# Block attention residual norm on one core: VectorE adds p to the first four tiles, and the order on TensorE around the first group changes

## The chip, the cores and the metric

The kernel runs on one core of a Trainium2 chip. The metric is the device time of one execution in microseconds. Five engines work side by side, each through its own queue in program order, and wait for each other by semaphores: TensorE (PE in the profile, with PEld for its weight loads), VectorE (DVE), ScalarE (ACT), GpSimd (POOL) and SyncE (SP), which here only issues transfers.

## The reference, cut to what matters

For each of 4 batches, x is 1024 rows (S) of 1024 numbers (H). The rows are cut into 8 blocks, summed, multiplied by Wk, normed and scored against a query; a softmax over the 8 scores weighs the block sums, and Wo turns the result into one row p of the batch. p is added to every row, the row is normalised over H, and x is added again:

```python
block_repr = inputs.reshape(B, n_blocks, block_size, H).sum(axis=2)
keys = jnp.einsum('bnh,kh->bnk', block_repr, Wk)
keys = keys / rms(keys) * rms_weight
attn = jax.nn.softmax(jnp.einsum('bnh,h->bn', keys, q), axis=-1)
attended = jnp.einsum('bn,bnh->bh', attn, block_repr)
x1 = inputs + jnp.einsum('bsh,kh->bsk', broadcast(attended), Wo)     # p
out = (x1 - mean(x1)) / jnp.sqrt(var(x1) + EPS) * ln_gamma + ln_beta
return inputs + out
```

## The kernel before, in words

All of x (16 MB) lies in one SBUF tensor X of 32 tiles, 8 to a batch, each 128 rows by 1024 numbers; `t` counts tiles over all batches, and `(b, j)` is batch and tile in it. Tiles 16 to 31 of X are also the room in which Wk and Wo are staged: Wo lies in batch 3's room (tiles 24 to 31) until TensorE has transposed it, and only then are batch 3's halves loaded by SyncE (`load_x(3, 0)`, `load_x(3, 1)`, L211). After the loads SyncE's queue holds the stores, two tiles each, as tiles become final (L235).

**Each batch has a chain that gives its p.** TensorE sums the blocks (`sums`, L673, four parts), ScalarE copies the sums (`r_copy`, L344), TensorE transposes them (`sums_t`, L683), VectorE copies (`rt_copy`, L506), TensorE multiplies by Wk and Wo (`keys` and `values`, L692, four parts each), ScalarE squares the keys (`kk_sum`, L355), VectorE scores them (`score`, L510), TensorE folds the scores (`rows`, L710, L711), VectorE and ScalarE work out the softmax in short steps (`row_a`, L524; `key_rms`, L360, L362; `row_b`, L530 to L542; `softmax_exp`, L366; `row_c`, L547, L551), ScalarE copies the values (`v_copy`, L348), TensorE spreads the weights (`attn_col`, L715), VectorE copies them (`col_a`, L556, L557), TensorE forms p (`p_rows`, L727, L731), and ScalarE copies p from PSUM into SBUF (`p_copy`, L371). For batch 0 p is formed in the PSUM tensor psA, for the others in psB. `p_rows` of batches 1 and 2 waits for the next batch's `r_copy`, as both use psB.

**Each tile has statistics.** ScalarE sums its rows (`rowsum`, L337). GpSimd adds p to the tile into one of two buffers x2 (`add_p`, L279), and waits before it for the square two tiles back. ScalarE squares that with the mean taken off and keeps the row sums (`square`, L385). After every four tiles ScalarE takes a first reciprocal root (`first_rstd`, L393, L395) and GpSimd works out the scale and shift of the four tiles in ten short steps (`stats`, L290 to L313). These go to TensorE, which transposes them (`stat_rows`, L749, L752), VectorE copies them (`lt_copy`, L588), and then TensorE forms for each tile the factors in psA (`a_tile`, L761) and the terms in psC (`c_tile`, L761); VectorE multiplies the tile by the first (`mult`, L592) and adds the second (`add`, L597).

**The order is written out by hand.** Each engine has a loop over the 32 tiles. TensorE and VectorE have two *places* for each tile, and the steps of the chains of batches 1, 2 and 3 stand at fixed places behind starts of -10, 4 and 20 (tables `START`, `TE`, `VE`); ScalarE has tables that say after which tile's square a step comes:

```python
R_AT = {1: 0, 2: 4, 3: 13}
P_AT = {1: 6, 2: 14, 3: 22}
NO_SUM, TWO_SUMS = (0, 4), (8, 8)
```

In ScalarE's loop a tile's turn is: square; after every fourth, `first_rstd`; the chain's steps due at t (`r_copy`, `kk_sum`, `key_rms`, `softmax_exp` with `v_copy`, `p_copy`, in this order); then no, one or two row sums of tiles further on, as `NO_SUM` and `TWO_SUMS` say. Three row sums of batch 1 stand ahead of the loop. GpSimd adds tiles 0 to 3, works out the statistics of group 0, and from then on those of a group follow the add of the tile behind the group (t = 8, 12, ...).

In front of its loop TensorE does the keys of batch 1, its values in two parts, `rows(1)`, the other two parts, `stat_rows(0, 0)` and three of the four sums of batch 2; the fourth comes at place 0. VectorE does `row_a(1)`, `row_b(1)`, `row_c(1)` and then `lt_copy(0, 0)`. In the loop, TensorE's tile t is: `a_tile(t)`, every fourth tile `stat_rows` of the next group, the steps of place 2t, `c_tile(t - 1)`, the steps of place 2t + 1. `attn_col(1)` is at place 1, `p_rows(1)` at place 2 and `sums_t(2)` at place 3.

Of the kernel before, what the change touches and what calls it, by code (L numbers as in the profile page):

```python
# [6 lines left out]
ALU = mybir.AluOpType  # L7
# [8 lines left out]
def bass_block_attention_residual_norm_kernel(  # L16
# [21 lines left out]
    B, S, H = x.shape  # L38
# [19 lines left out]
    with ExitStack() as ctx:  # L58
# [109 lines left out]
        rowsum_done = sem("rowsum_done")  # L168
        x2_done = sem("x2_done")
        sq_done = sem("sq_done")  # L170
        r0_step = sem("r0_step")
# [7 lines left out]

        N_CONST = 2  # L180
        ROW_STEPS = 16
        STAT_STEPS = 10
# [7 lines left out]
        VE = dict(rt_copy=-1, score=6, row_a=7, row_b=8, row_c=9, col_a=10, col_b=15, rc_copy=18)  # L190
        R_AT = {1: 0, 2: 4, 3: 13}
        KK_AT = {1: 3, 2: 10, 3: 18}
        RMS_AT = {1: 3, 2: 11, 3: 20}
        EXP_AT = {1: 3, 2: 13, 3: 20}
        P_AT = {1: 6, 2: 14, 3: 22}
        NO_SUM, TWO_SUMS = (0, 4), (8, 8)

        block = ctx.enter_context(nc.Block())

        def x_tile(b, j, lo=0, n=H):  # L200
            return X[:, bass.ds((b * NT + j) * H + lo, n)]


        @block.sync
        def _(sp):
# [24 lines left out]
            sp.wait_ge(w_psum, 4 * HC)  # L230
            load_x(3, 0)
            load_x(3, 1)
            with sp.Fori(0, B * NT // 2 - 1) as i:
# [10 lines left out]
        def _(pool):  # L244
# [31 lines left out]
            def add_p(t):  # L276
                if t >= 2:
                    pool.wait_ge(sq_done, t - 1)
                pool.tensor_tensor(x2[:, t % 2, :], X[:, t * H:(t + 1) * H],  # L279
                                   Pb[:, (t // NT % 2) * H:(t // NT % 2 + 1) * H], ALU.add).then_inc(x2_done, 1)  # L280
# [34 lines left out]

            for t in range(B * NT):
                if t % NT == 0:
                    pool.wait_ge(p_ready, t // NT + 1)
                add_p(t)
                if t == G - 1:  # L320
                    stats(0)
                if t > G and t % G == 0:
                    stats(t // G - 1)
# [4 lines left out]
        def _(act):  # L328
# [22 lines left out]
            def kk_sum(b):  # L351
                act.wait_ge(k_done, b + 1)
                if b >= 2:
                    act.wait_ge(x2_done, (b - 1) * NT)
                act.activation(Pb[:, bass.ds((b % 2) * H, QK)], psB[:, 0:QK], ACT.Square,  # L355
                               accum_out=st[:, 1:2]).then_inc(kk_summed, 1)
# [26 lines left out]
            def square(b, j):  # L383
                act.wait_ge(x2_done, b * NT + j + 1)
                act.activation(x2[:, j % 2, :], x2[:, j % 2, :], ACT.Square,  # L385
                               bias=negmu[:, bass.ds(b * NT + j, 1)],
# [37 lines left out]
            neg_mu(0)  # L424
            rowsum(1, 2)
            summed = NT + 3
            for t in range(B * NT):
# [25 lines left out]
        def _(dve):  # L453
# [130 lines left out]
            def lt_copy(b, g):  # L584
# [3 lines left out]
                dve.tensor_copy(LT[:, g, :], ps6h[0:K3, 0:G * P]).then_inc(lt_ready, 1)  # L588

            def mult(b, j):  # L590
                dve.wait_ge(a_ready, b * NT + j + 1)
# [27 lines left out]
            col_a(0)  # L619
            col_b(0)  # L620
            rt_copy(1)
            rc_copy(0)
# [21 lines left out]

            for place in range(START[1], 0):
                chain_steps(place)
            lt_copy(0, 0)
            for t in range(B * NT):
# [12 lines left out]
        def _(pe):  # L661
# [175 lines left out]
            for part in range(4):  # L837
                keys(1, part)
            values(1, 0)
            values(1, 1)  # L840
            rows(1)
            values(1, 2)
            values(1, 3)
            stat_rows(0, 0)
            for part in range(3):
                sums(2, part)

            def chain_steps(place):
                for c in range(1, B):
# [10 lines left out]
                    if k == TE["attn"]:  # L860
                        attn_col(c)
                    if c == 1 and place == 0:
                        sums(2, 3)
                    if c == 2 and 0 <= k - TE["sums"] < 4:
# [41 lines left out]
```

## Time and profile before

| | |
|---|---|
| median of 3 runs | 177.11 us (176.95 to 177.21) |
| the profiled execution | 177.01 us, span 175.3 us |
| PE busy | 145.1 us, 83% of the span |
| DVE busy | 114.7 us, 65% |
| ACT busy | 101.1 us, 58% |
| POOL busy | 95.6 us, 55% |
| mean granted clock of TensorE | 0.802 of full speed |

The span is what the profiler sees of the execution, from its first to its last instruction. The rest of the execution's own time lies around it. No engine is busy all the time, so the busy shares name no bound; the chain of waits and the order of time do. Times within the profile are counted from the start of the span.

### The profile page before, as it was taken

What the parts mean: (1) busy time and instruction counts of PE and PEld (TensorE: products, weight loads), DVE (VectorE), ACT (ScalarE), POOL (GpSimd) and SP (SyncE); (2) the same over time, 40 slices, a digit from 0 to 9 for tenths busy, and PEclk for the clock granted to TensorE, in tenths of its full rate; (3) what the DMA queues carried; (4) which work ended last, traced back from release to release, by engine and by line L of the source; (5) the groups of instructions that cost most, each with busy time, mean ns of one, the idle gap of its engine ahead of it and who ended that gap; (6) DMA issues with size and microseconds to landing.
All of it is one profiled execution on the core that took longest, in us unless ns stands there. A gap on an engine that the chain in (4) does not pass through costs nothing.

```text
span 175.3 us, 3353 instructions
## 1 busy us (share of the span) xinstructions
PE 145.1 (83%) x1249; PEld 63.1 (36%) x1249; DVE 114.7 (65%) x191; ACT 101.1 (58%) x209; POOL 95.6 (55%) x134
## 2 busy tenths in 40 slices
PE   3896998998989796999999799973979588878860
PEld 1233897986335422442323442421413001111100
DVE  0340745473220466677959899989489899998972
ACT  2094864445789369999695987968081562510000
POOL 7200000000496798899896589989079989740000
PEclk9999999999699997599999789996555555555555
DMA  3999999999999970060614235516032554345556
GB/s 151 407 417 413 409 407 409 408 410 405 406 409 405 408 306 2 4 241 0 239 78 165 103 140 239 201 44 239 0 147 112 222 210 199 152 196 203 239 225 253
DMA packets 10831, 42.17 MB, mean 241 GB/s; under 512 B 552, under 2 KB 576, under 8 KB 10816
## 3 DMA queue, kind: packets, MB, share of 16 engines
q1 hardware_dynamic: 10816, 41.96, 60.0%
q8 instruction: 10, 0.16, 0.4%
q14 instruction: 5, 0.04, 0.1%
HBM read 25.18 MB, written 16.78 MB: 239 GB/s over the span
## 4 chain that ended last, share of the span: by engine, by line
POOL 30%; PE 26%; DMA 11%; ACT 10%; issue 10%; DVE 6%; SPq 4%; POOLq 0%; DVEq 0%; ACTq 0%
POOL x L279 23%; DMA X<-in_L_cond_Wo_dram 11%; PE psB L692 8%; PE psC L761 5%; DVE X L597 5%; PE psB L673 4%; ACT x L385 4%; SPq L224 3%; ACT rowjunk L337 2%; PE psA L782 2%; PE psC L782 2%; ACT Pb L371 1%; PE psA L761 1%; PE ps L749 1%; PE psA L727 1%
## 5 line engine op out<-in xcount | busy, mean ns | idle before, releaser
L279 POOL TENSOR_TENSOR x<-X,Pb 128x1024 f32<-128x1024 f32 x32 | 74.9, 2368 | 49.3 <-ACT Pb L371 49.3
L385 ACT ACTIVATE x<-x,negmu 128x1024 f32<-128x1024 f32 x32 | 36.6, 1144 | 16.3 <-POOL x L279 16.0
L597 DVE TENSOR_TENSOR X<-X,psC 128x1024 f32<-128x1024 f32 x32 | 39.0, 1218 | 8.8 <-PE psC L761 7.9
L592 DVE TENSOR_TENSOR X<-X,psA 128x1024 f32<-128x1024 f32 x32 | 38.9, 1215 | 2.6 <-PE psA L761 2.5
L337 ACT ACTIVATE rowjunk<-X 128x1024 bf16<-128x1024 f32 x32 | 33.6, 1050 | 7.5 <-DMA X<-in_x_dram 7.2
L761 PE MATMUL psC<-ROWS,LT 96*128 96x512 bf16 x64 | 27.8, 529 | 9.9 <-DVE X L597 9.9
L761 PE MATMUL psA<-ROWS,LT 96*128 96x512 bf16 x64 | 26.9, 515 | 2.4 <-DVE LT L588 0.8
L673 PE MATMUL psB<-X,ones 128*32 128x512 f32 x128 | 17.0, 646 | 1.6 <-DMA X<-in_x_dram 1.6
L692 PE MATMUL psB<-WkT,rT 128*32 128x256 f32 (+1 forms) x320 | 17.2, 352 | 0.0
L692 PE MATMUL psB<-WoT,rT 128*32 128x256 f32 (+1 forms) x320 | 16.3, 339 | 0.0
L761 PEld LDWEIGHTS psC<-ROWS,LT 96*128 96x128 bf16 x64 | 4.7, 109 | 28.3 <-issue 27.9
L761 PEld LDWEIGHTS psA<-ROWS,LT 96*128 96x128 bf16 x64 | 4.8, 107 | 21.5 <-issue 16.1
L692 PEld LDWEIGHTS psB<-WkT,rT 128*32 128x32 f32 x320 | 9.4, 112 | 5.5 <-issue 2.6
L692 PEld LDWEIGHTS psB<-WoT,rT 128*32 128x32 f32 x320 | 9.5, 109 | 4.7 <-issue 2.7
L782 PE MATMUL psA<-identF,X 128*128 128x128 f32 x64 | 8.6, 277 | 1.2 <-DMA X<-in_L_cond_Wo_dram 0.7
L793 PE MATMUL psC<-ROWS 96*128 96x512 bf16 x22 | 7.0, 483 | 2.9 <-POOL ROWS L248 2.9
L506 DVE COPY rT<-psB 128x128 f32<-128x128 f32 x8 | 1.9, 285 | 10.5 <-PE psB L683 10.5
L605 DVE COPY WoT<-psC 128x512 f32<-128x512 f32 x8 | 5.2, 686 | 4.8 <-PE psC L782 4.8
L782 PE MATMUL psC<-identF,X 128*128 128x128 f32 x64 | 8.3, 273 | 0.0
L605 DVE COPY WkT<-psC 128x512 f32<-128x512 f32 x8 | 5.2, 685 | 4.2 <-PE psC L782 4.1
L782 PEld LDWEIGHTS psA<-identF,X 128*128 128x128 f32 x64 | 6.9, 140 | 2.2 <-DMA X<-in_L_cond_Wo_dram 1.0
L782 PEld LDWEIGHTS psC<-identF,X 128*128 128x128 f32 x64 | 7.2, 140 | 0.0
(115 smaller groups left out, 143.3 us busy)
## 6 DMA issues: line engine op xcount, KB each, us to landing
X<-in_x_dram SPq DMA_DIRECT2D x8, 2048.0 KB, 23.5
out_dram<-X SPq DMA_DIRECT2D x15, 1024.0 KB, 4.0
X<-in_L_cond_Wk_dram SPq DMA_DIRECT2D x4, 1024.0 KB, 16.2
X<-in_L_cond_Wo_dram SPq DMA_DIRECT2D x4, 1024.0 KB, 20.2
out_dram<-X SPq DMA_DIRECT2D x2, 512.0 KB, 2.8
x<-in_L_cond_ln_gamma_dram SPq DMA_DIRECT2D x1, 4.0 KB
x<-in_L_cond_ln_beta_dram SPq DMA_DIRECT2D x1, 4.0 KB
x<-in_cond_dram SPq DMA_DIRECT2D x1, 4.0 KB
```

What stands on the lines that cost most here:

```text
L224: sp.dma_start(stage(at)[:, k0:k0 + 3:2, :], dram[:, k0:k0 + 3:2, :]).then_inc(landed[m], 16)
L279: pool.tensor_tensor(x2[:, t % 2, :], X[:, t * H:(t + 1) * H], Pb[:, (t // NT % 2) * H:(t // NT % 2 + 1) * H], ALU.add).then_inc(x2_done, 1)
L337: act.activation(rowjunk[:, :], x_tile(b, j), ACT.Copy, scale=-1.0 / H, accum_out=negx[:, bass.ds(b * NT + j, 1)]).then_inc(rowsum_done, 1)
L385: act.activation(x2[:, j % 2, :], x2[:, j % 2, :], ACT.Square, bias=negmu[:, bass.ds(b * NT + j, 1)], accum_out=sqs[:, bass.ds(b * NT + j, ...
L592: dve.tensor_tensor(x_tile(b, j), x_tile(b, j), psA[:, :], ALU.mult).then_inc(mult_done, 1)
L597: dve.tensor_tensor(x_tile(b, j), x_tile(b, j), psC[:, :], ALU.add).then_inc(final_done, 1)
L605: dve.tensor_copy(WT[:, 4 * h:4 * h + 4, k * P:(k + 1) * P], psC[:, h * HALF:(h + 1) * HALF].rearrange("p (c k) -> p c k", c=4)).then_inc( ...
L673: last = mm(psB[32 * q:32 * q + 32, 0:HALF], ones[:, 3 - i:35 - i], X[:, at:at + HALF], start=(i == 0), stop=(i == NT // 2 - 1))
L692: last = mm(psB[32 * q:32 * q + 32, at + lo:at + lo + n], rT[:, c, :], WT[:, c, k:k + n], start=(c == 0), stop=(c == HC - 1))
L761: last = mm(ps[:, f * HALF:(f + 1) * HALF], LT[:, j // G, (j % G) * P:(j % G + 1) * P], ROWS[0:K3, at + f * HALF:at + (f + 1) * HALF], sta ...
L782: last = nc.tensor.transpose(ps[:, c * P:(c + 1) * P], X[:, at:at + P], identF[:, :])
L793: mm(psC[:, 0:HALF], ROWS[0:K3, 0:P], ROWS[0:K3, 0:HALF], start=True, stop=True)
```

## The change

VectorE gets a function `head_add`, four times, behind `col_b(0)`: it adds p, read from psA where TensorE left it, to tiles 0 to 3 of x and writes the result into tiles 28 to 31 of X. ScalarE squares these four in place there, and not from x2. GpSimd's adds begin with tile 4, and its statistics of group 0 stand behind the add of tile 5. SyncE issues the load of batch 3's last four tiles only when four squares are done.

On TensorE `rows(1)` moves ahead of the second part of batch 1's values, `stat_rows(0, 0)` moves ahead of the third part, and the four sums of batch 2 move behind the first `a_tile`: two at place 0 and two at place 1, behind `attn_col(1)`. On VectorE `lt_copy(0, 0)` moves ahead of `row_b(1)`. On ScalarE `r_copy(1)` comes after square 1 and not square 0; one row sum of the three ahead of the loop goes, none are made at t = 0 to 3, two at t = 4, 5 and 8.

```diff
--- before.py
+++ after.py
@@ -167,6 +167,7 @@
         nmu_step = sem("nmu_step")
         rowsum_done = sem("rowsum_done")
         x2_done = sem("x2_done")
+        y0_done = sem("y0_done")
         sq_done = sem("sq_done")
         r0_step = sem("r0_step")
         stat_step = sem("stat_step")
@@ -178,6 +179,7 @@
         final_done = sem("final_done")
 
         N_CONST = 2
+        HEAD = 4
         ROW_STEPS = 16
         STAT_STEPS = 10
 
@@ -188,17 +190,20 @@
         START = {1: -10, 2: 4, 3: 20}
         TE = dict(sums_t=-1, keys=1, values=6, rows=8, sums=8, attn=11, p_rows=12, c_rows=17)
         VE = dict(rt_copy=-1, score=6, row_a=7, row_b=8, row_c=9, col_a=10, col_b=15, rc_copy=18)
-        R_AT = {1: 0, 2: 4, 3: 13}
+        R_AT = {1: 1, 2: 4, 3: 13}
         KK_AT = {1: 3, 2: 10, 3: 18}
         RMS_AT = {1: 3, 2: 11, 3: 20}
         EXP_AT = {1: 3, 2: 13, 3: 20}
         P_AT = {1: 6, 2: 14, 3: 22}
-        NO_SUM, TWO_SUMS = (0, 4), (8, 8)
+        NO_SUM, TWO_SUMS = (0, 1, 2, 3), (4, 5, 8)
 
         block = ctx.enter_context(nc.Block())
 
         def x_tile(b, j, lo=0, n=H):
             return X[:, bass.ds((b * NT + j) * H + lo, n)]
+
+        def head_tile(j):
+            return X[:, (B * NT - HEAD + j) * H:(B * NT - HEAD + j + 1) * H]
 
 
         @block.sync
@@ -229,6 +234,7 @@
             load_x(2, 1)
             sp.wait_ge(w_psum, 4 * HC)
             load_x(3, 0)
+            sp.wait_ge(sq_done, HEAD)
             load_x(3, 1)
             with sp.Fori(0, B * NT // 2 - 1) as i:
                 sp.wait_ge(final_done, 2 * i + 2)
@@ -274,7 +280,7 @@
             pool.memset(fence[:, :], 0.0).then_inc(consts_done, 1)
 
             def add_p(t):
-                if t >= 2:
+                if t >= HEAD + 2:
                     pool.wait_ge(sq_done, t - 1)
                 pool.tensor_tensor(x2[:, t % 2, :], X[:, t * H:(t + 1) * H],
                                    Pb[:, (t // NT % 2) * H:(t // NT % 2 + 1) * H], ALU.add).then_inc(x2_done, 1)
@@ -313,13 +319,14 @@
                 done(pool.tensor_tensor(part(2), rep(RMd[:, :, :]), part(1), ALU.subtract))
 
 
-            for t in range(B * NT):
+            pool.wait_ge(p_ready, 1)
+            for t in range(HEAD, B * NT):
                 if t % NT == 0:
                     pool.wait_ge(p_ready, t // NT + 1)
                 add_p(t)
-                if t == G - 1:
+                if t == HEAD + 1:
                     stats(0)
-                if t > G and t % G == 0:
+                if t > G and t % G == 0 and t > HEAD + 1:
                     stats(t // G - 1)
             stats(B * NT // G - 1)
 
@@ -351,7 +358,7 @@
             def kk_sum(b):
                 act.wait_ge(k_done, b + 1)
                 if b >= 2:
-                    act.wait_ge(x2_done, (b - 1) * NT)
+                    act.wait_ge(x2_done, (b - 1) * NT - HEAD)
                 act.activation(Pb[:, bass.ds((b % 2) * H, QK)], psB[:, 0:QK], ACT.Square,
                                accum_out=st[:, 1:2]).then_inc(kk_summed, 1)
 
@@ -381,8 +388,13 @@
                 act.wait_ge(nmu_step, 2 * b + 2)
 
             def square(b, j):
-                act.wait_ge(x2_done, b * NT + j + 1)
-                act.activation(x2[:, j % 2, :], x2[:, j % 2, :], ACT.Square,
+                if b * NT + j < HEAD:
+                    act.wait_ge(y0_done, j + 1)
+                    y = head_tile(j)
+                else:
+                    act.wait_ge(x2_done, b * NT + j + 1 - HEAD)
+                    y = x2[:, j % 2, :]
+                act.activation(y, y, ACT.Square,
                                bias=negmu[:, bass.ds(b * NT + j, 1)],
                                accum_out=sqs[:, bass.ds(b * NT + j, 1)]).then_inc(sq_done, 1)
 
@@ -422,8 +434,7 @@
             rowsum(1, 1)
             p_copy(0)
             neg_mu(0)
-            rowsum(1, 2)
-            summed = NT + 3
+            summed = NT + 2
             for t in range(B * NT):
                 b, j = divmod(t, NT)
                 if t and j == 0:
@@ -587,6 +598,11 @@
                     dve.wait_ge(c_ready, (b - 1) * NT + (g + 1) * G)
                 dve.tensor_copy(LT[:, g, :], ps6h[0:K3, 0:G * P]).then_inc(lt_ready, 1)
 
+            def head_add(j):
+                dve.wait_ge(p_ready, 1)
+                dve.wait_ge(w_psum, 4 * HC)
+                dve.tensor_tensor(head_tile(j), x_tile(0, j), psA[:, :], ALU.add).then_inc(y0_done, 1)
+
             def mult(b, j):
                 dve.wait_ge(a_ready, b * NT + j + 1)
                 dve.tensor_tensor(x_tile(b, j), x_tile(b, j), psA[:, :], ALU.mult).then_inc(mult_done, 1)
@@ -618,6 +634,8 @@
             row_c(0)
             col_a(0)
             col_b(0)
+            for j in range(HEAD):
+                head_add(j)
             rt_copy(1)
             rc_copy(0)
             score(1)
@@ -642,9 +660,10 @@
                     if k == VE["rc_copy"]:
                         rc_copy(c, place // 2)
 
-            for place in range(START[1], 0):
+            row_a(1)
+            lt_copy(0, 0)
+            for place in range(START[1] + VE["row_b"], 0):
                 chain_steps(place)
-            lt_copy(0, 0)
             for t in range(B * NT):
                 b, j = divmod(t, NT)
                 mult(b, j)
@@ -837,13 +856,11 @@
             for part in range(4):
                 keys(1, part)
             values(1, 0)
+            rows(1)
             values(1, 1)
-            rows(1)
+            stat_rows(0, 0)
             values(1, 2)
             values(1, 3)
-            stat_rows(0, 0)
-            for part in range(3):
-                sums(2, part)
 
             def chain_steps(place):
                 for c in range(1, B):
@@ -859,8 +876,9 @@
                             values(c, k - TE["values"])
                     if k == TE["attn"]:
                         attn_col(c)
-                    if c == 1 and place == 0:
-                        sums(2, 3)
+                    if c == 1 and place < 2:
+                        sums(2, 2 * place)
+                        sums(2, 2 * place + 1)
                     if c == 2 and 0 <= k - TE["sums"] < 4:
                         sums(3, k - TE["sums"])
                     if k == TE["p_rows"]:
```

## Rows read from the trace of the kernel before

**Rows 1.** The page's part 4, chain of waits: shares of the span by engine

```profile
POOL 30%; PE 26%; DMA 11%; ACT 10%; issue 10%; DVE 6%; SPq 4%; POOLq 0%; DVEq 0%; ACTq 0%
```

**Rows 2.** Chain in order of time, 64 to 76 us: start, us, what

```profile
64.12 1.04 PE psB L673 x8
65.19 0.60 ACT RB L344
...
66.91 1.04 ACT rowjunk L337 x2
...
69.08 1.00 ACT Pb L371 x2
...
71.12 1.14 ACT x L385 x2
...
75.44 0.24 POOL SM L313
```

**Rows 3.** Timeline, 46 to 66 us: start, us, engine, line, operation, count, [idle before]

```profile
46.15 9.37 POOL L279 TENSOR_TENSOR x<-X,Pb 128x1024 f32<-128x1024 f32 x4 [40.15 <-ACT Pb L371]
...
49.92 0.60 ACT L344 ACTIVATE RB<-psB 128x512 f32<-128x512 f32 x1
...
51.80 3.66 PE L692 MATMUL psB<-WkT,rT 128*32 128x256 f32 x64
...
57.27 0.37 ACT L355 ACTIVATE Pb<-psB 128x256 f32<-128x256 f32 x1
57.45 0.19 POOL L290 TENSOR_SCALAR var<-sqs 128x4 f32<-128x4 f32 x1 [1.93 <-ACT r L395]
...
58.30 0.19 PE L710 MATMUL ps<-fold,st 128*1 128x32 f32 x1 [1.11 <-DVE psB L510]
...
59.28 0.19 DVE L530 SCALAR_TENSOR_TENSOR ps<-ps,ROWS 1x8 f32<-1x8 f32 x1 [0.47 <-ACT ROWS L362]
...
60.27 0.40 PE L749 MATMUL ps<-identB,SM 128*32 128x128 bf16 x8
...
60.80 2.78 PE L673 MATMUL psB<-X,ones 128*32 128x512 f32 x24
...
61.06 0.39 ACT L348 ACTIVATE Pb<-psB 128x256 f32<-128x256 f32 x1
...
61.26 1.32 DVE L551 TENSOR_SCALAR ROWS<-ROWS 1x32 f32<-1x32 f32 x1
...
62.57 1.15 ACT L385 ACTIVATE x<-x,negmu 128x1024 f32<-128x1024 f32 x1
...
64.16 1.22 DVE L592 TENSOR_TENSOR X<-X,psA 128x1024 f32<-128x1024 f32 x1 [1.13 <-PE psA L761]
...
65.05 0.48 PE L715 MATMUL ps<-ROWS 1*128 1x128 f32 x2
```

**Rows 4.** Timeline, 118 to 131 us, and the four executions of line 551

```profile
118.18 4.67 POOL L279 TENSOR_TENSOR x<-X,Pb 128x1024 f32<-128x1024 f32 x2
...
118.24 2.33 DVE L551 TENSOR_SCALAR ROWS<-ROWS 1x32 f32<-1x32 f32 x1
...
126.76 1.02 ACT L371 ACTIVATE Pb<-psB 128x1024 f32<-128x1024 f32 x1 [4.73 <-PE ps L731]
...
129.36 0.21 ACT L395 ACTIVATE r<-r 128x4 f32<-128x4 f32 x1
...
130.40 0.19 POOL L290 TENSOR_SCALAR var<-sqs 128x4 f32<-128x4 f32 x1
...
L551 DVE TENSOR_SCALAR ROWS<-ROWS x4: 240/926/2334, 40.9 to 118.2; 1x32 f32<-1x32 f32 x4
```

**Rows 5.** Busy time and clock of one stretch; TensorE's keys just after it

```profile
core 0: us, PE busy (x) PEld busy (x) DVE busy (x) ACT busy (x) POOL busy (x), PEclk, DMA share, GB/s
...
68.00:70.00 2.00, 0.77 (x3) 0.04 (x2) 1.19 (x1) 2.00 (x5) 1.51 (x1) 0.54 0.00 0
...
72.95 1.94 PE L692 MATMUL psB<-WkT,rT 128*32 128x256 f32 x16
```

**Rows 6.** SyncE's queue, issue of the last load of x

```profile
42.34 4.90 SPq L211 DMA_DIRECT2D X<-in_x_dram  x1
```


## The prediction

> **What bounds the kernel now.** I read the page's chain of waits first: GpSimd (POOL) leads it with 30%, then TensorE (PE) and ScalarE (ACT) [rows 1]. POOL adds p to each tile (9.37 / 4 = 2.34 us [rows 3]), ACT squares the sum, POOL turns four squares into the factors of a group. So the end hangs on when each batch's p is copied (`p_copy`), because POOL cannot go on without it. What must be followed is therefore not how early the first group is ready, but when the second, third and fourth `p_copy` come.
>
> Next I read the chain in order of time around the edited stage. From 64 to 76 us it does not run through POOL's adds. It goes: last sums of batch 2 on PE, `r_copy(2)` on ACT at 65.19, square, row sum, square, `p_copy(1)` (L371, its second piece listed at 69.08), row sum, square at 71.12, factors of group 1 on POOL until 75.44 + 0.24 = 75.68, and then PE, which transposes them [rows 2]. The reader is to see that ACT works through this stretch without a pause, so that each piece put between `r_copy(2)` and `p_copy(1)` is on the path.
>
> Third comes the timeline of the engines from 42 to 66 us, for the cost of each part [rows 3]; then two later places where the offset could change [rows 4], and TensorE's clock [rows 5].
>
> **The head start.** Up to `p_copy(0)` nothing changes. POOL starts its first add at 46.15, and its factors of group 0 begin at 57.45 after 1.93 us of waiting; PE takes them at 60.27 [rows 3]. In the changed kernel VectorE adds four tiles. The nearest row is its multiply with one operand in PSUM, 1.22 us [rows 3]; four take at most 4.9, so they end by 51.1 and perhaps at 50.7, as such operations overlap a little. They delay nothing: VectorE's next work, `rt_copy(1)`, cannot start before `r_copy(1)` ends at 49.92 + 0.60 = 50.52 and PE's transposes have followed. A square in place in X has the same form as one in x2, so I take 1.14 for it [rows 2]. ACT: first square at 46.15 + 1.22, about 47.4; two of them until 49.7; `r_copy(1)` at 49.92 as before, for it waits for sums on PE that nothing here moves; two squares until 52.8; the two short operations until 53.4. The factors then take 60.27 - 57.45 = 2.8 and are there at 56.3, some **3.9 us earlier**. POOL adds tiles 4 and 5 beside this, from 46.15 to 50.9.
>
> **The chain of batch 1.** The keys run at 51.80 for 3.66 as before, to 55.46 [rows 3]. ACT sums their squares at 57.27 now, because its queue is late; in the changed kernel it waits for the keys and starts at 55.5, so `score(1)` and PE's `rows(1)` move from 58.30 to about 56.6, 1.7 us earlier. VectorE now takes `lt_copy(0, 0)` ahead of `row_b(1)`. Its cost: PE does one part of values (3.66 / 4 = 0.92) and then `stat_rows` (60.80 - 60.27 = 0.53), to 58.1; the copy ends at 58.6 and `row_b`, which could have begun at 57.6, begins 1 us late. From its start `v_copy(1)` is 61.06 - 59.28 = 1.78 away and the last copy of `row_c` (L551) 61.26 - 59.28 = 1.98; that copy takes 1.32 now and 0.24 at its shortest [rows 3, 4], which it should take beside an idle POOL, and POOL is idle there, waiting for square 4. So `row_c` ends at 58.6 + 1.98 + 0.24, about 60.9, ACT's `v_copy(1)` moves from 61.06 to 60.4, square 4 from 62.57 to 60.8, and VectorE's first multiply from 64.16 to 61 [rows 3]. All of that is earlier by 2 to 3 us.
>
> **Where it stops.** At t = 4 ACT has `r_copy(2)` right behind square 4, and this needs all four sums of batch 2. PE works without a pause from 58.30 (the row names a wait of 1.11 ahead of it, and no later row of PE up to the sums has one) to the end of these sums, 64.12 + 1.04 = 65.16, that is 6.86 us [rows 2, 3]. The same work stands there afterwards, plus one part of values (0.92), which was ahead of `rows(1)`, plus `attn_col(1)`, which was behind the sums (0.48): 56.6 + 6.86 + 0.92 + 0.48 = 64.86. So `r_copy(2)` starts 0.3 us earlier, and ACT, free since 62.0, waits 2.8 us for it. That wait is where the head start of 3.9 goes. The row sums taken out of t = 1, 2, 3 (and one from ahead of the loop) could have filled such a gap, but they stand behind `r_copy(2)`: two at t = 4 and two at t = 5, where there were none and one. Three more row sums of 1.04 [rows 2] lie between `r_copy(2)` and `p_copy(1)`: 3.12. `p_copy(1)` comes 3.12 - 0.3 = **2.8 us later**, at 71.8 for 69.0 (its data are there some 3 us after `r_copy(2)` starts, as now). Square 6 has its tile: POOL may add it from 62 on, and tile 7 after square 5 at 68.5, done at 70.9.
>
> Behind it everything waits. POOL's add of tile 8 and PE's `sums_t(2)` both wait for this copy; on PE the tiles of t = 2 and the keys of batch 2 are queued behind `sums_t(2)`. Then come the same row sum, square and factors: group 1's end at 75.68 + 2.8, and PE's transposes at t = 3 with them. No work that stands behind these two gates can be done ahead of them, so the time is not won back, and the chain from there on is the old one, 2.8 later.
>
> **The last row sum.** One row sum fewer is done by t = 8, so the last falls at t = 22, between `p_copy(3)` and square 23. That square's reciprocal root ends at 129.36 + 0.21 = 129.57; 1.04 later is 130.61, and with 0.08 to hand over, POOL's factors start at 130.69 for 130.40 [rows 4]: **+0.3**. From there POOL is nearly always busy and carries it to the end.
>
> **The transfer.** The last load of x is now issued after four squares, at about 53 instead of 42.34 [rows 6]. Behind it on SyncE's queue stand only the stores, the first due when tile 1 is final, later than that; the loads ahead of it in the rings are still moving. Even from 53 it has over 30 us until PE's sums of batch 3 want it. Cost 0, and up to some 3 us if it landed behind its reader, which I exclude.
>
> Sum: 2.8 + 0.3 = 3.1, less a tenth for the overlaps that I rounded up, on the profiled execution's 177.01 us (span 175.3): **180.0**. That execution stands 0.1 below the median of 177.11, which is within the spread of the runs.
>
> **TensorE's clock.** PE runs at half speed (1.2 GHz) in the stretch from 68 to 70 us, and a part of keys still takes 1.94 at 72.95 where one takes 0.92 at full speed [rows 3, 5]. PE is idle for more than half of the stretch from 68 to 70 now; the changed kernel leaves it idle about 2.8 us longer than that. If the clock returns as long after PE's restart as now, this moves with everything else and costs 0. If it returns later, up to two parts and two pairs of tiles run slow, 2 x 1.0 + 0.5 less the wait that PE has before the transposes: up to 2 us. I take 0, as the restarted work is the same. The Trainium skill (TensorE: Matmul & The Clock Gate, What's actually happening) says that the slow clock is the default and that activity releases it; by this the return follows the restart, and the sum stays at 180.0, where the other end would make it 182.
>
> **Rivals.**
> 1. *A small copy finds a gap* (the faster side). `row_c(3)`'s L551 lasts 2.33 us for 32 numbers: it started at 118.24, POOL's add at 118.18, and it ended with that add [rows 4]. Were it 0.06 us ahead of the add, it would take 0.24, the shortest of the four. PE's `p_rows(3)` and `p_copy(3)`, for which ACT waits 4.73 us, would come 2.1 us earlier, and 4.0 if the clock also stayed at full speed: 177.9, or **176.0**, faster. It decides from an offset of 0.06 us between VectorE and POOL. For it: the margin is tiny. Against: both engines get there from the same `p_copy(2)`, by the same steps, and the three runs before lie within 0.3 us. 4% for 176.0, 5% for 177.9. The Trainium skill (GPSIMD Engine Reference, Specifications) says that GpSimd shares its interfaces with VectorE instructions in a two-port mode; the copy of 32 numbers, SBUF on both sides, shows this with 0.24 to 2.33 us, and the multiply with one operand in PSUM keeps its 1.22 beside POOL.
> 2. *The row sums cost nothing*: if ACT had time for them before its data are there, `p_copy(1)` would keep its place and only -0.3 and +0.3 remain: **177.0**, no change. Against: the chain shows ACT gapless. 5%.
> 3. *The head start reaches the end*: group 0 ready 3.9 earlier moves the whole, less the +0.3: 173.4. It needs batch 2's sums by 62, and PE has no room for that. 2%.
> 4. *The clock returns late* or a later L551 just misses its gap (2.35): 181 to 182.4. 14%.
>
> **How the numbers follow.** My forecast, 179.3 to 180.7, has 70%. The range, 178.0 to 181.9, takes in most of rival 4. What a measurement here can tell from no change is 0.2%, 0.35 us. Faster: 4 + 2 = 6%; same: 5%; slower: 89%.
>
> **What would show it.** Factors of group 0 at 53.5 to 56.3; `r_copy(2)` near 64.9 with some 2.8 us of ACT idle ahead of it on PE's sums; four row sums before `p_copy(1)` at about 71.8; POOL waiting about 3 us at its add of tile 8; group 1's factors ending near 78.5; PE idle before `sums_t(2)` for 4 us or more; then all rows of before 2.8 later until 127, and 3.1 after. The prediction is wrong if `p_copy(1)` comes before 70, or if the distance from the second to the fourth copy of p changes by over 0.5 us.

## The result, and the profile after

The changed kernel takes **180.06 us** (median of 4 runs, 179.83 to 180.75) against 177.03 us for the kernel before (4 runs, 176.76 to 177.21). The ratio is 1.0179, with a 95% interval of 1.0147 to 1.0211: slower by 1.8%. The forecast was 180.0 us, slower. The profiled execution took 180.75 us (span 179.0), the longest of the four, 3.74 us over the profiled one of before; its terms are compared with that difference, not with the medians' 3.03. In what follows medians and ranges take in every run, while ratios leave out the runs that fell in a slower state of the chip, two in experiment 3 and one in experiment 7.

Lines of the changed kernel's page: the span, the chain of waits by engine (part 4), and GpSimd's adds (part 5).

```profile
span 179.0 us, 3357 instructions
...
PE 37%; POOL 15%; ACT 14%; DMA 11%; DVE 8%; issue 8%; SPq 4%; POOLq 0%; DVEq 0%; ACTq 0%
...
L285 POOL TENSOR_TENSOR x<-X,Pb 128x1024 f32<-128x1024 f32 x28 | 65.6, 2367 | 61.0 <-ACT Pb L378 50.9
```

POOL's share of the chain fell from 30% to 15%, and its adds from 32 to 28: VectorE does take that work over, and the result is slower all the same [rows 1]. The chain in order of time shows where it goes now (start, us, what):

```profile
65.02 0.60 ACT RB L351
65.62 1.04 ACT rowjunk L344 x2
...
66.69 1.15 ACT rowjunk L344 x2
...
68.97 1.05 ACT rowjunk L344 x2
...
72.32 1.01 ACT Pb L378 x2
...
73.46 1.09 PE psB L702 x4
```

This is the stretch of [rows 2]. Between `r_copy(2)` at 65.02 and `p_copy(1)` (L378, whose pieces are listed from 72.32) stand four row sums (L344), two pairs, where one stood before; behind `p_copy(1)` comes PE's `sums_t(2)` (L702) at 73.46. The timeline of the same kernel, with the rows that answer to [rows 3]:

```profile
46.17 4.61 DVE L604 TENSOR_TENSOR X<-X,psA 128x1024 f32<-128x1024 f32 x4
46.22 4.72 POOL L285 TENSOR_TENSOR x<-X,Pb 128x1024 f32<-128x1024 f32 x2 [40.22 <-ACT Pb L378]
...
50.26 0.60 ACT L351 ACTIVATE RB<-psB 128x512 f32<-128x512 f32 x1 [0.40 <-PE psB L692]
...
53.77 0.19 POOL L296 TENSOR_SCALAR var<-sqs 128x4 f32<-128x4 f32 x1 [2.83 <-ACT r L407]
...
56.30 0.23 POOL L319 TENSOR_TENSOR SM<-RMd,SM 128x24 bf16<-128x24 f32 x1
...
56.93 0.19 PE L729 MATMUL ps<-fold,st 128*1 128x32 f32 x1 [0.26 <-DVE psB L521]
...
61.10 1.15 ACT L397 ACTIVATE x<-x,negmu 128x1024 f32<-128x1024 f32 x1
61.16 1.22 DVE L608 TENSOR_TENSOR X<-X,psA 128x1024 f32<-128x1024 f32 x1
...
65.02 0.60 ACT L351 ACTIVATE RB<-psB 128x512 f32<-128x512 f32 x1 [2.68 <-PE psB L692]
65.52 1.05 ACT L344 ACTIVATE rowjunk<-X 128x1024 bf16<-128x1024 f32 x1
...
66.69 1.06 ACT L344 ACTIVATE rowjunk<-X 128x1024 bf16<-128x1024 f32 x1
...
72.22 1.00 ACT L378 ACTIVATE Pb<-psB 128x1024 f32<-128x1024 f32 x1
...
73.40 2.36 POOL L285 TENSOR_TENSOR x<-X,Pb 128x1024 f32<-128x1024 f32 x1 [2.01 <-ACT Pb L378]
...
73.46 1.09 PE L702 MATMUL psB<-identF,RB 128*128 128x128 f32 x4 [5.24 <-ACT Pb L378]
...
78.67 0.24 POOL L319 TENSOR_TENSOR SM<-RMd,SM 128x24 bf16<-128x24 f32 x1
```

The reader is to see two things in it. The first rows are all early: VectorE's four adds in 4.61 us, group 0's factors at 53.77 (57.45 before), PE's `rows(1)` (L729) at 56.93 (58.30), square 4 at 61.10 (62.57), the first multiply at 61.16 (64.16). Then the waits in brackets: ACT stands 2.68 us at `r_copy(2)` for PE's sums, and after its row sums POOL has stood 2.01 us and PE 5.24 us for `p_copy(1)`, which comes at 72.22 for 68.99.

The rows that answer to [rows 4] (the copy of 32 numbers, `p_copy(3)`, POOL's add of tile 24, and its factors of group 5):

```profile
121.68 2.33 DVE L562 TENSOR_SCALAR ROWS<-ROWS 1x32 f32<-1x32 f32 x1
...
130.19 1.02 ACT L378 ACTIVATE Pb<-psB 128x1024 f32<-128x1024 f32 x1 [4.72 <-PE ps L750]
...
131.38 2.37 POOL L285 TENSOR_TENSOR x<-X,Pb 128x1024 f32<-128x1024 f32 x1 [5.10 <-ACT Pb L378]
134.13 0.19 POOL L296 TENSOR_SCALAR var<-sqs 128x4 f32<-128x4 f32 x1 [0.38 <-ACT r L407]
```

From `p_copy(3)` to the factors is 134.13 - 130.19 = 3.94 us; it was 130.40 - 126.76 = 3.64 [rows 4]. The copy of 32 numbers takes 2.33 us again. And TensorE's clock, busy time by stretch, for [rows 5]:

```profile
core 0: us, PE busy (x) PEld busy (x) DVE busy (x) ACT busy (x) POOL busy (x), PEclk, DMA share, GB/s
...
76.00:78.00 2.00, 2.00 (x17) 0.60 (x16) 1.97 (x3) 1.94 (x6) 1.38 (x7) 0.50 0.03 8
78.00:80.00 2.00, 2.00 (x19) 0.72 (x19) 1.67 (x5) 1.97 (x5) 1.78 (x5) 0.62 0.56 223
```

PE restarts at 73.46 and is still at half speed until inside the stretch from 78 to 80. In the kernel before it restarted at 70.22, and the clock came back inside the stretch from 74 to 76 (two rows of that trace, the second with the same columns as above):

```profile
70.22 1.09 PE L683 MATMUL psB<-identF,RB 128*128 128x128 f32 x4 [1.45 <-ACT Pb L371]
...
74.00:76.00 2.00, 1.76 (x22) 0.36 (x11) 1.83 (x7) 1.97 (x4) 1.61 (x7) 0.75 0.20 76
```

### The profile page after: what moved, and what is told of

The parts are those of the page before. It is cut to its first block, busy times and chain, and to the rows that moved or that the text cites. A ratio compares the mean times of both kernels' runs of the same rounds, so it can differ in the third digit from the quotient of the medians.

```text
span 179.0 us, 3357 instructions
## 1 busy us (share of the span) xinstructions
PE 144.6 (81%) x1249; PEld 62.4 (35%) x1249; DVE 118.3 (66%) x195; ACT 100.8 (56%) x209; POOL 86.4 (48%) x130
## 4 chain that ended last, share of the span: by engine, by line
PE 37%; POOL 15%; ACT 14%; DMA 11%; DVE 8%; issue 8%; SPq 4%; POOLq 0%; DVEq 0%; ACTq 0%
DMA X<-in_L_cond_Wo_dram 11%; PE psB L711 11%; POOL x L285 11%; PE psB L692 7%; DVE X L613 5%; PE psC L780 5%; ACT rowjunk L344 5%; ACT x L397 5%; SPq L229 3%; PE psA L780 3%; PE psA L801 2%; ACT Pb L378 2%; PE psC L801 2%; PE psB L746 1%; ACT RB L351 1%
## 5 line engine op out<-in xcount | busy, mean ns | idle before, releaser
L285 POOL TENSOR_TENSOR x<-X,Pb 128x1024 f32<-128x1024 f32 x28 | 65.6, 2367 | 61.0 <-ACT Pb L378 50.9
L397 ACT ACTIVATE x<-x,negmu 128x1024 f32<-128x1024 f32 x28 | 32.0, 1143 | 14.2 <-POOL x L285 13.9
L344 ACT ACTIVATE rowjunk<-X 128x1024 bf16<-128x1024 f32 x32 | 33.6, 1050 | 7.5 <-DMA X<-in_x_dram 7.2
L780 PE MATMUL psC<-ROWS,LT 96*128 96x512 bf16 x64 | 26.7, 511 | 10.1 <-DVE X L613 10.1
L812 PE MATMUL psC<-ROWS 96*128 96x512 bf16 x22 | 7.5, 513 | 2.9 <-POOL ROWS L254 2.9
L702 PE MATMUL psB<-identF,RB 128*128 128x128 f32 x16 | 3.0, 318 | 6.7 <-ACT Pb L378 5.2
```

The costliest lines, as they stand in the source:

```text
L344: act.activation(rowjunk[:, :], x_tile(b, j), ACT.Copy, scale=-1.0 / H, accum_out=negx[:, bass.ds(b * NT + j, 1)]).then_inc(rowsum_done, 1)
L397: act.activation(y, y, ACT.Square, bias=negmu[:, bass.ds(b * NT + j, 1)], accum_out=sqs[:, bass.ds(b * NT + j, 1)]).then_inc(sq_done, 1)
L780: last = mm(ps[:, f * HALF:(f + 1) * HALF], LT[:, j // G, (j % G) * P:(j % G + 1) * P], ROWS[0:K3, at + f * HALF:at + (f + 1) * HALF], sta ...
L812: mm(psC[:, 0:HALF], ROWS[0:K3, 0:P], ROWS[0:K3, 0:HALF], start=True, stop=True)
```

## The experiments

Each time is a median, each ratio against runs of the kernel before on the same chip, with its 95% interval.

**1. Row sums back.** The rest of the change stays.

```diff
-        NO_SUM, TWO_SUMS = (0, 1, 2, 3), (4, 5, 8)
+        NO_SUM, TWO_SUMS = (0, 4), (8, 8)
+            rowsum(1, 2)
-            summed = NT + 2
+            summed = NT + 3
```

> The changed kernel with the row sums on ScalarE where they were before (three ahead of the loop, none at t = 0 and 4, two at 8); the head adds on VectorE and the new order on TensorE stay. Theory (three more row sums between r_copy(2) and p_copy(1) are the loss): r_copy(2) stays near 65.0, p_copy(1) comes at about 68.8 (3.4 us earlier than in the changed kernel), and the whole takes 177.03 - 0.2 = 176.8 us. Rival (the new order on TensorE and VectorE is the loss, the row sums only fill waits): p_copy(1) stays near 72 and the whole stays at 180.

177.44 us (10 runs), ratio 1.0025 (1.0009 to 1.0041). The rival falls: with the new order on PE and the old places of the row sums, 2.6 of the 3.0 us are gone. But it is 0.6 above what I expected, and a little slower than before where a small gain was forecast. The timeline of this run, PE's `stat_rows(0, 0)`, `r_copy(2)` and `p_copy(1)`:

```profile
58.10 0.40 PE L769 MATMUL ps<-identB,SM 128*32 128x128 bf16 x8 [0.60 <-POOL SM L319]
...
65.30 0.60 ACT L351 ACTIVATE RB<-psB 128x512 f32<-128x512 f32 x1 [1.64 <-PE psB L693]
...
69.10 1.00 ACT L378 ACTIVATE Pb<-psB 128x1024 f32<-128x1024 f32 x1
```

`r_copy(2)` is not early at all (65.30; 65.19 before). The row sums at t = 1 and 2 stand ahead of squares 2 and 3, so group 0's factors start later than in the changed kernel (55.28 for 53.77), and PE waits 0.60 us for them with batch 2's sums queued behind. That pointed to the order on PE; experiments 5 and 11 take it apart.

**2. Row sums alone.** The edit of the row sums of the change, in the kernel before.

```diff
-        NO_SUM, TWO_SUMS = (0, 4), (8, 8)
+        NO_SUM, TWO_SUMS = (0, 1, 2, 3), (4, 5, 8)
-            rowsum(1, 2)
-            summed = NT + 3
+            summed = NT + 2
```

> The kernel before with the changed kernel's places of the row sums alone (two ahead of the loop, none at t = 0 to 3, two at 4, 5 and 8). Theory: p_copy(1) moves from 69.0 to 69.0 + 3 x 1.04 + 2 x 0.1 = 72.3, the last row sum adds 0.3, and the whole takes 177.03 + 3.3 + 0.3 = 180.6 us, as slow as the changed kernel or a little slower, with nothing else of the change in it. Rival (the order on TensorE and VectorE is the loss): 177 us.

180.68 us, ratio 1.0199 (1.0181 to 1.0217), where the theory had 180.6. `r_copy(2)` and `p_copy(1)` in this run:

```profile
65.03 0.60 ACT L344 ACTIVATE RB<-psB 128x512 f32<-128x512 f32 x1 [1.38 <-PE psB L672]
...
72.23 1.00 ACT L371 ACTIVATE Pb<-psB 128x1024 f32<-128x1024 f32 x1
```

`p_copy(1)` is 3.24 us later than before, with no head add and no new order. This part alone is as slow as the whole change.

**3. Row sums in ScalarE's waits.** In the changed kernel.

```diff
-        NO_SUM, TWO_SUMS = (0, 1, 2, 3), (4, 5, 8)
+        NO_SUM, TWO_SUMS = (0, 1, 4, 5, 6), (3, 7, 8, 9)
+            rowsum(1, 2)
-            summed = NT + 2
+            summed = NT + 3
```

> The changed kernel with the row sums put where ScalarE waits: three ahead of the loop, one at t = 2, two at t = 3 (ahead of the wait for batch 2's sums), none at t = 4, 5, 6, two at t = 7, 8, 9. Theory (ScalarE's queue between r_copy(2) and p_copy(1) sets p_copy(1)): with no row sum there it comes as soon as squares 5 and 6 are done or its data are there, at about 67.9, 1.1 us earlier than in the kernel before and 4.3 earlier than in the changed one; the head start is then worth about 1 us: 176.0 us, faster than both. Rival (the order on TensorE is the loss): not under 179. A third way: PE's data for p_copy(1) come no earlier than 67.8, so nothing below 175.8 is to be had.

177.08 us (12 runs), ratio 0.9996 (0.9976 to 1.0017): no difference from before can be seen, and the gain of 1 us expected did not come. The runs spread widely, from 176.38 to 181.5. In the profiled run (176.57 us) `p_copy(1)`, POOL's factors of group 2 and `p_copy(2)`:

```profile
67.67 1.00 ACT L378 ACTIVATE Pb<-psB 128x1024 f32<-128x1024 f32 x1
...
84.46 0.20 POOL L296 TENSOR_SCALAR var<-sqs 128x4 f32<-128x4 f32 x1 [0.73 <-ACT r L407]
...
96.37 1.02 ACT L378 ACTIVATE Pb<-psB 128x1024 f32<-128x1024 f32 x1
```

The first half of the theory holds: `p_copy(1)` comes 1.3 us earlier than before. The second does not: `p_copy(2)` is only 0.64 earlier than the 97.01 of before, and POOL waits 0.73 for the reciprocal roots of group 2, behind the double row sums at t = 8 and 9.

**4. Exponentials in PSUM.** In the changed kernel; the last copy of `row_c` then reads PSUM.

```diff
-        sc = [in_sbuf[i] if i in (1, 2, 5, 6, 7) else in_psum[i] for i in range(8)]
+        sc = [in_sbuf[i] if i in (1, 2, 5, 7) else in_psum[i] for i in range(8)]
```

> The changed kernel with the softmax's exponentials in PSUM and not SBUF, so that row_c's last copy of 32 numbers (2.33 us beside GpSimd's add for batch 3, 0.24 where GpSimd idles) reads PSUM. Theory of the second rival in the prediction (this copy waits for GpSimd's running add because both sides lie in SBUF): it takes under 0.4 us each time, p_copy(3) comes 2.1 us earlier, up to 4.0 if TensorE's clock then stays up, and the whole takes 178.0 to 176.1 us. If the copy waits for another reason (its order behind the reciprocal, its write into SBUF), it still takes up to 2.33 and the whole stays at 180.

177.89 us, ratio 1.0035 (1.0018 to 1.0051), that is 2.2 us under the changed kernel. The copy, and `p_copy(3)`:

```profile
121.30 0.26 DVE L562 TENSOR_SCALAR ROWS<-ps,ROWS 1x32 f32<-1x32 f32 x1
...
127.49 1.02 ACT L378 ACTIVATE Pb<-psB 128x1024 f32<-128x1024 f32 x1 [2.39 <-PE ps L750]
```

The copy takes 0.26 us in all four places (0.24 to 2.33 before), and ACT's wait for `p_copy(3)` falls from 4.72 to 2.39 us. TensorE's clock still fell to half in this run ahead of `p_rows(3)` (0.50 from 124 to 128 us), so the larger figure of 4.0 was not reached.

**5. Head part alone.** Adds on VectorE and `r_copy(1)` after square 1 stay; row sums (as in experiment 1) and the order on TensorE and VectorE are those of before. On TensorE, against the changed kernel:

```diff
+            values(1, 1)
             rows(1)
-            values(1, 1)
-            stat_rows(0, 0)
             values(1, 2)
             values(1, 3)
+            stat_rows(0, 0)
+            for part in range(3):
+                sums(2, part)
...
-                    if c == 1 and place < 2:
-                        sums(2, 2 * place)
-                        sums(2, 2 * place + 1)
+                    if c == 1 and place == 0:
+                        sums(2, 3)
```

On VectorE `lt_copy(0, 0)` goes back behind `row_c(1)`.

> The head part alone: VectorE adds p to tiles 0 to 3 and ScalarE squares them in place, r_copy(1) after square 1, but TensorE's and VectorE's order around the first group and ScalarE's row sums are those of before. The run with the row sums back took 177.44 us with PE waiting 0.60 us for group 0's factors ahead of stat_rows(0, 0) and attn_col(1) ahead of the sums of batch 2. Theory (the new order on TensorE puts attn_col(1), 0.45, and a wait for the factors ahead of batch 2's sums, and these eat what the head adds give): without it PE's wait of 1.11 ahead of rows(1) is gone, r_copy(2) starts at about 64.1 and the whole takes 176.0 us. Rival (VectorE's adds themselves bring nothing, and the order costs nothing): 177.0 to 177.5.

175.99 us (12 runs, 175.34 to 177.94), ratio 0.9954 (0.9926 to 0.9982): **faster than before**, by what was expected. The profiled run, 175.39 us, is one of the shortest. PE's `rows(1)`, `stat_rows(0, 0)` and `attn_col(1)`, then `r_copy(2)` and `p_copy(1)`:

```profile
56.89 0.19 PE L729 MATMUL ps<-fold,st 128*1 128x32 f32 x1
...
58.65 0.39 PE L768 MATMUL ps<-identB,SM 128*32 128x128 bf16 x8
...
63.42 0.48 PE L734 MATMUL ps<-ROWS 1*128 1x128 f32 x2
63.56 0.60 ACT L351 ACTIVATE RB<-psB 128x512 f32<-128x512 f32 x1 [1.23 <-PE psB L692]
...
67.36 1.00 ACT L378 ACTIVATE Pb<-psB 128x1024 f32<-128x1024 f32 x1
```

PE waits for no other engine on this way, `attn_col(1)` (L734) stands behind the sums, and `r_copy(2)` comes at 63.56, 1.63 us before its place in [rows 2] (64.1 was expected). VectorE's adds are worth something. Experiment 1 differs from this run by the order alone, and there `r_copy(2)` came 1.74 us later: with the row sums in their old places, the new order takes the gain away. The head part with the moved row sums and the old order was not run.

**6. Exponentials in PSUM, in the kernel before.** The edit of experiment 4.

> The kernel before with the exponentials in PSUM. If the wait of row_c's last copy for GpSimd's add is the same lever there as in the changed kernel (177.89 against 180.06, 2.2 us), 177.07 - 2.2 = 174.9 us, with p_copy(3) at about 124.0. If it hung on the changed kernel's offset, 177.

174.79 us, ratio 0.9885 (0.9855 to 0.9915). `p_copy(3)` comes 2.34 us earlier than in [rows 4]:

```profile
124.42 1.02 ACT L371 ACTIVATE Pb<-psB 128x1024 f32<-128x1024 f32 x1 [2.60 <-PE ps L731]
```

The lever is the same in both kernels.

**7. Experiments 3 and 4 together**, with `NO_SUM, TWO_SUMS = (0, 1, 4, 5, 6), (3, 7, 12, 17)`.

> The changed kernel with both: exponentials in PSUM, and the row sums in ScalarE's waits, now with the double ones at t = 3, 7, 12 and 17 (the run with double ones at 7, 8, 9 had p_copy(1) 1.3 us early, but POOL waited 0.73 for the reciprocal roots of group 2 and p_copy(2) was only 0.6 early). Theory: p_copy(1) at 67.7, p_copy(2) at 95.7, p_copy(3) 3.4 earlier than before; 177.07 - 1.3 - 2.2 = 173.6 us. If the 1.3 us do not get past batch 2's chain on TensorE, 174.9.

175.84 us (8 runs, 173.99 to 177.97), ratio 0.9899 (0.9861 to 0.9937). It misses 173.6; only three of the eight runs come near it (173.99, 174.02, 174.08), the other five are at 175.7 and above, and it is no better than experiment 6. Why a kernel with its row sums in these places spreads by 4 us is open.

**8. The last row sum earlier**, in the changed kernel.

```diff
-        NO_SUM, TWO_SUMS = (0, 1, 2, 3), (4, 5, 8)
+        NO_SUM, TWO_SUMS = (0, 1, 2, 3), (4, 5, 8, 9)
```

> The changed kernel with one more double row sum, at t = 9, so that the last falls at t = 21 and none stands between p_copy(3) and square 23. Theory (that one costs 0.3 us at the end): 180.06 - 0.3 = 179.8, with POOL's factors of group 5 right behind its add of tile 24. If the extra sum at t = 9 delays batch 2's chain instead, 180.1 or more.

180.72 us, ratio 1.0217 (1.0181 to 1.0254): not faster than the changed kernel. POOL's factors of group 2, `p_copy(2)`, `p_copy(3)` and POOL's factors of group 5:

```profile
88.24 0.20 POOL L296 TENSOR_SCALAR var<-sqs 128x4 f32<-128x4 f32 x1 [0.73 <-ACT r L407]
...
100.15 1.02 ACT L378 ACTIVATE Pb<-psB 128x1024 f32<-128x1024 f32 x1
...
130.37 1.02 ACT L378 ACTIVATE Pb<-psB 128x1024 f32<-128x1024 f32 x1 [4.33 <-PE ps L750]
...
134.00 0.20 POOL L296 TENSOR_SCALAR var<-sqs 128x4 f32<-128x4 f32 x1
```

Both readings are in the rows. From `p_copy(3)` to the factors is 3.63 us again, as before the change, so the last row sum is what costs 0.3 there. But the one moved to t = 9 makes POOL wait 0.73 for group 2, the way from `p_copy(1)` to `p_copy(2)` grew from 28.23 to 28.76 us, and the way from `p_copy(2)` to `p_copy(3)` from 29.74 to 30.22. These two cost 1.01 us, the last row sum gives 0.31 back, and the difference, 0.70, agrees with the medians (180.72 for 180.06). The two profiled executions hide it, as this one was 0.83 us ahead at `p_copy(1)` (71.39), for a reason given below.

**9. Head part and exponentials in PSUM**: the edits of experiments 5 and 4.

> The head part alone (175.99 us) together with the exponentials in PSUM (2.2 us off in the kernel before and in the changed one). Theory (the two gains lie in different stages, p_copy(1) and the way from p_copy(2) to p_copy(3), and add up): 173.8 us, 1.8% under the kernel before. If TensorE's clock falls elsewhere and takes some back, 174.8.

174.31 us, ratio 0.9833 (0.9808 to 0.9859), that is 2.9 us under the 177.17 of the kernel before measured beside it. It is 0.5 above the 173.8 expected. That figure took 2.2 from 175.99 as measured beside 176.96, not 177.17; by the ratios, 0.9954 x 0.9885 = 0.984, the two gains add up within the intervals.

**10. The same, and one row sum moved from t = 5 to t = 3**: `NO_SUM, TWO_SUMS = (0, 4, 5), (3, 8)`.

> The same with the row sum of t = 5 moved to t = 3, ahead of ScalarE's wait of 1.2 us for batch 2's sums, so that none stands between r_copy(2) and p_copy(1). Theory: p_copy(1) then waits for square 6, whose tile POOL has at 65.8, and comes at 67.0 for 67.4: 173.4 us. If r_copy(2) is late by the moved sum, 173.8 or more.

**173.73 us**, ratio 0.9811 (0.9777 to 0.9844), the fastest version of the study. The 0.6 us by which it lies under experiment 9 are within the two intervals, so the moved row sum is not shown to pay. In its profile `r_copy(2)` came at 63.77 with no wait ahead of it, but `p_copy(1)` at 67.34, where 67.0 was expected: ACT waits for POOL's tile ahead of square 6, as POOL may add that tile only after square 4, which the moved row sum delays:

```profile
66.19 1.15 ACT L397 ACTIVATE x<-x,negmu 128x1024 f32<-128x1024 f32 x1 [0.70 <-POOL x L285]
```

**11. Order alone.** The new order on TensorE and VectorE, in the kernel before; the edit of experiment 5, the other way round.

> The kernel before with the new order on TensorE and VectorE alone: no adds on VectorE, row sums and r_copy(1) as before. Theory (the order needs the head start to be of use, as stat_rows(0, 0) now stands ahead of batch 1's last values and batch 2's sums): rows(1) stays at 58.3, PE waits about 1 us for group 0's factors at 60.24, and batch 2's sums end at 58.3 + 6.86 + 0.92 + 0.48 + 1.0 = 67.6; r_copy(2) comes 2.4 us later and the whole takes 177.0 + 2.4 = 179.4 us. Rival (the order costs nothing by itself): 177 us.

180.85 us (6 runs, 179.31 to 181.51), ratio 1.0224 (1.0198 to 1.0250). The profiled run is the shortest of the six, 179.31 us, and it follows the theory closely. PE's `rows(1)`, `stat_rows(0, 0)` and `attn_col(1)`, then `r_copy(2)` and `p_copy(1)`:

```profile
58.27 0.19 PE L711 MATMUL ps<-fold,st 128*1 128x32 f32 x1 [1.71 <-DVE psB L510]
...
60.23 0.40 PE L750 MATMUL ps<-identB,SM 128*32 128x128 bf16 x8 [0.82 <-POOL SM L313]
...
65.03 0.48 PE L716 MATMUL ps<-ROWS 1*128 1x128 f32 x2
...
67.43 0.60 ACT L344 ACTIVATE RB<-psB 128x512 f32<-128x512 f32 x1 [1.64 <-PE psB L674]
...
71.23 1.00 ACT L371 ACTIVATE Pb<-psB 128x1024 f32<-128x1024 f32 x1
```

PE waits 1.71 us (1.11 before) and 0.82 us with batch 2's sums queued behind, and `r_copy(2)` is 2.24 us late. The other five runs are up to 2.2 us longer than this one; no trace shows that part, and it stays open.

## Why the prediction was right

**The head start** was sized well: factors of group 0 complete at 56.3 by the prediction, 56.53 in the trace; `rows(1)` at 56.6, measured 56.93; square 4 at 60.8, measured 61.10; first multiply at 61, measured 61.16. They are 0.16 to 0.33 late, because PE's sums of batch 1 ended later in this execution and moved `r_copy(1)` from 49.92 to 50.26. The copy of 32 numbers in `row_c(1)` took 0.24 us beside an idle POOL, as forecast (60.89; 1.32 before). The load of batch 3's last tiles was issued at 53.1, and the transfers ended between 64 and 66 us, as before (DMA share 0.41 there, 0.35 before); its cost of 0 held.

**Where it stops**: `r_copy(2)` was forecast for 64.86 and came at 65.02, ACT's wait ahead of it for 2.8 us and was 2.68. That hit is partly luck: `rows(1)` was 0.33 late, and from there to `r_copy(2)` passed 8.09 us, not the 8.26 of the forecast's sum, so that two errors half cancelled. That all four row sums then stand in the way is shown twice: taken out of the change they give back 2.6 us (experiment 1), alone in the kernel before they cost 3.6 (experiment 2).

**A term that was mis-sized**: three row sums at 1.04 each, 3.12, less 0.3, made `p_copy(1)` 2.8 later; it was 3.23 later. From 65.02 to 72.22 are 7.20 us where 3.80 passed before, so the three cost 3.40. The rows show why: the second row sum of a pair starts 1.17 us after the first (65.52 and 66.69), not 1.04; in the code each waits for the one ahead of it. With two pairs, 3 x 1.04 + 2 x 0.13 = 3.38. I had taken only row sums that stood next to a square, though the trace of before holds a pair at t = 8 (75.47 and 76.63). The forecast's wait of POOL at tile 8, about 3 us, did not follow from its own numbers: tile 7 done at 70.9 and the copy done near 73 give about 2, and 2.01 was measured.

**The clock**, taken at 0 with an upper end of 2 us, cost a little. PE stood idle for 5.24 us ahead of its restart, 3.8 longer than the 1.45 of before and not 2.8. The half speed then lasted from the restart at 73.46 until inside the stretch from 78 to 80; before, from 70.22 until inside the stretch from 74 to 76. So the restart was 3.24 later and the return of the clock more than that. An `a_tile` at 78.06 took 1.03 us where it took 0.68 before, `stat_rows` 0.61 for 0.40, and PE took up the keys behind `stat_rows` 3.50 us later, where POOL's factors of group 1 had come 3.23 later. That 0.27 is the difference. The Trainium skill (TensorE: Matmul & The Clock Gate, What's actually happening) says that activity releases the slow clock. The trace agrees in kind, as the clock came back after PE's restart in both kernels, but not as long after it.

**The last row sum**: +0.3 forecast, 3.94 - 3.64 = 0.30 measured, and gone when it was moved (experiment 8).

Together 3.23 + 0.27 + 0.30 = 3.80, for 3.74 of the profiled executions (`p_copy(3)` is 3.43 later, POOL's factors of group 5 are 3.73 later); the prediction had 3.1. That the medians' 3.03 is so near to the forecast is luck: the steps gave 0.6 more than forecast, and this execution began late. Experiment 8 runs the same program up to t = 9, and there `p_copy(1)` came at 71.39, 0.83 earlier: 0.32 of it stood already at `p_copy(0)`, the rest came with shorter sums of batch 1. With such a start the steps would give 3.73 - 0.83 = 2.9 (an estimate; no trace shows the other three executions).

**The rivals.** The first, that the copy of 32 numbers finds a gap, did not occur: it started about 0.04 us into POOL's add (an estimate: three adds from 119.31 in 6.98 us put the second at 121.64), for 0.06 before, and took 2.33 us again. Its mechanism is real, though: with PSUM as its source the copy takes 0.26 and both kernels gain 2.2 us. The Trainium skill (SBUF — State Buffer, SBUF: two separate sides) describes an exclusive lock on a port pair that GpSimd shares with some VectorE instructions, held for the whole instruction; the trace agrees, as the copy ended with the add. The rivals by which the row sums cost nothing, or the head start reaches the end, fall with experiments 1 and 2; of the head start, 1.0 us does reach the end where the old order stays (experiment 5).

**What I did not see** was the sign of the new order. I counted its 0.92 and 0.48 us on PE, but set them against the whole head start, and so made the order look free. The head adds alone gain 1.0 us; with the new order added they lose 0.4; the order alone, without the head start, costs 3.7. These do not add up to one figure for each part. At `r_copy(2)` the order cost 1.74 us with the head start (experiment 1 against 5) and 2.24 without it; PE's wait for group 0's factors was 0.60 us in the one and 0.82 in the other. The rest of the 3.7 is the part of experiment 11 that stays open.

## What to carry to other kernels

A head start is worth only what the next batch's chain can use: look for the first instruction on each in-order queue that waits for something the edit does not make earlier, here `r_copy(2)`, and ask what stands behind it. Filler work such as row sums cost 3.6 us between such a wait and the next step that others wait for (experiment 2). With the row sums ahead of the wait that step came 1.4 us earlier than with them in their old places (67.67 in experiment 3, 69.10 in experiment 1), though it is not shown that the kernel as a whole gained by it. When a change bundles a good part with a new order, run the parts alone: here the good part gained 0.5% and the rest turned it into a loss of 1.8%.

## What the runs showed of the hardware

- A VectorE copy of 32 numbers on one partition, SBUF to SBUF, took 0.24 us beside an idle GpSimd and 0.53 to 2.35 us beside running adds, and in the longest cases ended with the add; with its source in PSUM it took 0.26 us in every place. It cost 2.2 us of the whole kernel.
- VectorE's four adds with one operand in PSUM took 4.61 us beside GpSimd's adds, and those took 2.36 us each, for 2.34 in the kernel before, where VectorE had no such adds.
- Two ScalarE row sums in a row start 1.17 us apart, one next to a square 1.04.
- TensorE's sums of batch 1 took 5.34 us in the changed kernel, with the granted clock at 0.50 from 46 to 48 us, and 3.64 us in the runs of experiments 1, 5 and 8, whose work on TensorE up to there is the same; in the kernel before they took 5.05. It cost about 0.5 us here: from `p_copy(0)` to `r_copy(1)` passed 5.24 us, and 4.75 in experiment 8. What decides it is not settled.
